# Input products of a two-layer recurrence moved from chunks of four steps into each step's own bank

**Trace summary.** One profiled execution on the slowest core, in us unless ns is written; L12 is line 12 of the kernel. 1 busy time (PEld: TensorE's weight loads), 2 busy tenths in 40 slices (PEclk: granted clock), 3 DMA queues, 4 the chain that ended last, 5 costly groups with the idle time before them and its releaser, 6 DMA issues.

```text
span 1129.0 us, 30231 instructions
## 1 busy us (share of the span) xinstructions
PE 945.2 (84%) x11135; PEld 746.9 (66%) x11166; DVE 833.2 (74%) x2366; ACT 569.3 (50%) x1295; POOL 306.8 (27%) x490
## 2 busy tenths in 40 slices
PE   4999689999999999999998985958687787887875
PEld 2453378888888888888887765925475655655643
DVE  1657467777777777777778558765858999999995
ACT  0221354545454555454554472048855676676664
POOL 0000044322333332223333000580001333333332
PEclk8999899999999999999999997968868999999998
DMA  9110000000000000000000121002000000000001
GB/s 365 43 37 1 0 3 21 2 1 0 0 0 0 0 0 0 0 1 0 0 3 2 69 82 29 1 1 113 1 1 1 8 12 19 18 10 19 18 12 38
DMA packets 7597, 26.19 MB, mean 23 GB/s; under 512 B 881, under 2 KB 5233, under 8 KB 5745
## 3 DMA queue, kind: packets, MB, share of 16 engines
q1 hardware_dynamic: 7536, 25.38, 6.1%
HBM read 21.18 MB, written 4.19 MB: 22 GB/s over the span
## 4 chain that ended last, share of the span: by engine, by line
DVE 32%; PE 27%; ACT 18%; issue 14%; DMA 2%; DVEq 2%; POOL 2%; ACTq 1%; SPq 0%
ACT area_s L566 6%; ACT area_x L532 5%; DVE area_s L626 4%; PE bank L497 4%; DVE h L642 4%; ACT tc L571 3%; PE bank L203 3%; DVE area_x L1473 3%; DVE shi L645 3%; PE bank L188 3%; PE bank L447 2%; PE bank L827 2%; POOL h L1104 2%; DMA area_x<-in_lowu 2%; PE bank L1278 2%
## 5 line engine op out<-in xcount | busy, mean ns | idle before, releaser
L566 ACT ACTIVATE area_s<-area_s 128x256 f32<-128x256 f32 x256 | 103.7, 417 | 220.0 <-DVE area_s L626 218.2
L447 PE MATMUL bank<-shi,area_h 128*128 128x64 f16 x4032 | 160.0, 193 | 17.4 <-DVE shi L645 17.0
L447 PEld LDWEIGHTS bank<-shi,area_h 128*128 128x128 f16 x4032 | 140.5, 98 | 37.6 <-DVE shi L645 29.4
L626 DVE SCALAR_TENSOR_TENSOR area_s<-bank,mx,area_x 128x256 f32<-128x256 f32 x252 | 110.7, 476 | 29.1 <-PE bank L447 18.2
L497 PE MATMUL bank<-res,area_w 128*128 (+1 forms) x512 | 118.3, 384 | 7.2 <-DVE res L662 7.2
L497 PEld LDWEIGHTS bank<-res,area_w 128*128 128x128 f32 x512 | 94.8, 190 | 20.9 <-issue 9.3
L489 PE MATMUL bank<-area_w 128*128 (+1 forms) x768 | 95.9, 276 | 8.9 <-ACT area_x L532 5.7
L497 PE MATMUL bank<-area_s 128*128 128x256 f32 x384 | 94.1, 388 | 10.0 <-POOL area_s L1613 9.9
L447 PE MATMUL bank<-slo,area_h 128*128 128x64 f16 x2016 | 100.7, 193 | 0.0
L642 DVE SCALAR_TENSOR_TENSOR h<-area_s,tc 128x128 f32 (+1 forms) x128 | 44.5, 347 | 71.2 <-ACT tc L571 71.2
L489 PEld LDWEIGHTS bank<-area_w 128*128 128x128 f16 x768 | 72.9, 99 | 22.3 <-issue 10.8
(11 more groups left out here) (217 smaller groups left out, 1995.5 us busy)
## 6 DMA issues: line engine op xcount, KB each, us to landing
res<-in_xt SPq DMA_DIRECT2D x2, 2048.0 KB, 14.0
out_xt<-res SPq DMA_DIRECT2D x16, 256.0 KB, 2.5
area_w<-in_wqkv SPq DMA_DIRECT2D x1, 3072.0 KB, 10.4
area_w<-in_wh SPq DMA_DIRECT2D x2, 1024.0 KB, 12.3
area_w<-in_wx SPq DMA_DIRECT2D x2, 1024.0 KB, 23.4
area_s<-in_wsm SPq DMA_DIRECT2D x1, 1024.0 KB, 5.4
area_x<-in_lowv SPq DMA_DIRECT2D x1, 1024.0 KB, 7.3
area_x<-in_lowu SPq DMA_DIRECT2D x1, 1024.0 KB, 17.9
```

Of the source, the lines that this page charges most:

```text
L447: mm = pe.matmul(gps[l][half][:, b * N:(b + 1) * N], w[l][:, k, col], s_[l][:, k, :], start=(start and w is ws[0] and b == 0 and k == 0), ...
L566: act.activation(gat[l][:, v, :], pre[l][:, v, :], ACT.Tanh).then_inc(sg(f"tanh{ab}{l}"), 1)
L626: dve.scalar_tensor_tensor(pre[l][:, v, :], gps[l][half][:, 0:PB // 2 * N].rearrange("p (b n) -> p b n", n=N), inv, xv[:, v, :], ALU.mult, ...
```

**Timings so far.**

- time, median of 3: 1126.79 us (1124.63 to 1129.4)
- the profiled execution: 1130.88 us, its span 1129.0 us
- granted clock over the span: 0.952
- PE busy: 945.2 us, 84%
- DVE busy: 833.2 us, 74%
- ACT busy: 569.3 us, 50%
- POOL busy: 306.8 us, 27%
- PE busy from 300 to 450 us: 139.48 of 150 us, granted clock 1.00
- L626 DVE, add of products and inputs: x252, mean 476 ns
- L566 ACT, tanh of half the gates: x256, mean 417 ns
- L571 ACT, tanh of the cell: x128, mean 310 ns
- L642 DVE, new state: x128, mean 347 ns
- L489 PE, layer 0's input products: x768, busy 95.9 us

**Computes.**

```python
x = x + tanh(gelu(lowrank(x) + x @ W.T + bias + cond) @ weight @ aux1 @ aux2 + b0)
x = x + mix_ffn(lstm(x, h0=cond, Wx, Wh, b))         # "layer 0", then F
x = x + attention(lstm(x, h0=cond, Wx, Wh, b))       # "layer 1", then routed attention
x = x + bitlinear_ffn(gated_scan(cond, x))

def lstm(x, h, Wx, Wh, b):                           # 64 steps, c starts at 0
    a = x[t] @ Wx + b + h @ Wh                       # 256 x 1024 each; gates i, f, o, g
    c = sigmoid(f) * c + sigmoid(i) * tanh(g);  h = sigmoid(o) * tanh(c)

def mix_ffn(h):                                      # h_prev: the state one step earlier
    r = sigmoid((mu_r * h + (1 - mu_r) * h_prev) @ W_r.T)
    k = (mu_k * h + (1 - mu_k) * h_prev) @ W_k.T
    return r * (relu(k) ** 2 @ W_v.T)
```

**Patch.** The input products of each step are accumulated straight into the step's own PSUM bank, where the recurrent products are added later: one bank per layer and step parity, 512 columns wide. A matmul with 32 rows puts the bias in. On TensorE the order within a step is: recurrent products of layer 0, a part of F, recurrent products of layer 1, then the input products of the next step of both layers. The tanh reads the bank with a scale. X1 and X2 are no stages any more (18 slots instead of 19). X2 and F are half-precision products in three parts too, so the weights and the inputs `res`, the mixed states and the squares are split into high (ScalarE) and low (VectorE) parts. Mixing moves from GpSimd to VectorE, squaring to ScalarE. The scales are powers of two from bounds (sums of absolute values on ScalarE) taken in the first stage, and the initial state goes through the same recurrent products. In the first stage, inputs are loaded per group.

```diff
+            def x_part(l, c, s):
+                t = CT * c + s
+                if not isinstance(t, int) or t >= 2:
+                    pe.wait_ge(sg(f"tanhB{l}"), t - 1)
...
+                pe.matmul(gbank(l, s)[:], brow[l][0:32], bind[l][0:32].rearrange("p b n -> p (b n)"),
+                          start=True, stop=False)
+                if s == 0:
+                    pe.wait_ge(sg(("x1_split", "x2_split")[l]), c + 1)
...
+                for half in range(2):
+                    mm = products(l, s, half, ((wxh[l], src(0)), (wxl[l], src(0)), (wxh[l], src(1))))
+            def slot(q):                                   # on TensorE
+                st = stages(q)
+                for s in range(CT):
+                    if st["S1"] is not None:
+                        h_part(0, st["S1"], s)
+                    if st["F"] is not None and s in (1, 2):
+                        f_part({1: "k", 2: "r"}[s], st["F"])
+                    if st["S2"] is not None:
+                        h_part(1, st["S2"], s)
+                    if st["F"] is not None and s == 2:
+                        f_part("v", st["F"])
+                    if st["S1"] is not None and s + 1 < CT:
+                        x_part(0, st["S1"], s + 1)
+                    elif has_next(st["S1"]):
+                        x_part(0, st["S1"] + 1, 0)
+                    if st["S2"] is not None and s + 1 < CT:
+                        x_part(1, st["S2"], s + 1)
+                    elif s + 1 == CT and st["F"] is not None:
+                        x_part(1, st["F"], 0)
```

On ScalarE and VectorE each step is split in two (gates and cell, then state), with a piece of F's work in the inner place between them and another behind:

```diff
+            def inner(q, s, l):                            # ScalarE
...
+                    if (s, l) == (0, 1):
+                        mix_high("k", f)
+                    if (s, l) == (1, 0):
+                        mix_high("r", f)
...
+                    if (s, l) == (3, 1):
+                        act.wait_ge(sg("x2_done"), f + 1)
+                        x_high(1, f)
+                if (s, l) == (2, 0) and has_next(st["S1"]):
+                    x_high(0, st["S1"] + 1)
+            def inner(q, s, l):                            # VectorE
...
+                if (s, l) == (0, 0):
+                    difference(f)
+                if (s, l) == (0, 1):
+                    mix("r", f, 0)
+                if (s, l) == (3, 0):
+                    gate_v(f)
+            def outer(q, s, l):                            # VectorE
...
+                    if (s, l) == (0, 0):
+                        mix("k", f, 0)
+                        mix("k", f, 1)
+                    if (s, l) == (0, 1):
+                        mix_low("k", f)
+                        mix("r", f, 1)
+                    if (s, l) == (1, 0):
+                        mix_low("r", f)
+                    if (s, l) == (2, 0):
+                        key_low(f)
+                    if (s, l) == (3, 0):
+                        residual(f)
+                    if (s, l) == (3, 1):
+                        x_low(1, f)
+                if (s, l) == (2, 1) and has_next(st["S1"]):
+                    x_low(0, st["S1"] + 1)
```

Loads of the first stage:

```diff
-            sp.dma_start(wsm[:, 0:4], a["wsm"][:, 0:4]).then_inc(ld["w0"], 16)
-            sp.dma_start(lowv, a["lowv"]).then_inc(ld["low"], 16)
-            for k in range(KB):
-                sp.dma_start(res[:, k, :], a["xt"][:, k, :]).then_inc(ld["x"], 16)
-            sp.dma_start(lowu, a["lowu"]).then_inc(ld["low"], 16)
+            group(0)
+            sp.dma_start(wsm[:, 0:1], a["wsm"][:, 0:1]).then_inc(ld["wd"], 16)
+            sp.dma_start(wsm[:, 1:4], a["wsm"][:, 1:4]).then_inc(ld["w0"], 16)
+            group(1)
```

More of the change, by code:

```diff
@@ L129, in build @@
         bank = [ctx.enter_context(nc.psum_tensor(f"bank{j}", [P, 512], F32)) for j in range(8)]
-        gps = [[bank[4], bank[5]], [bank[6], bank[7]]]
-        ld = {k: sem(f"loaded_{k}") for k in ("x", "low", "small", "w0", "w1", "wx0", "wx1", "wh0", "wh1")}
+        ld = {k: sem(f"loaded_{k}") for k in ("small", "wd", "w0", "w1", "wx0", "wx1", "wh0", "wh1")}
+        ldg = [sem(f"loaded_group{g}") for g in range(NG)]
         S = {}
@@ L154, in build, with premultiply @@
         BO, LNG, LNB, B3, ALPHA = 24, 26, 28, 30, 32
+        PIECES = [(slice(0, D), 1), (slice(D, 2 * D), 0), (slice(2 * D, G4), 1)]
         def l0_pe(pe):
-            pe.wait_ge(ld["w0"], 16)
-            for j in range(KB):
-                for k in range(KB):
[L162 to L172, removed]
+            def premultiply(dst, lhs, rhs):
+                for j in range(KB):
+                    for k in range(KB):
+                        last = pe.matmul(dst[:, j * D:(j + 1) * D], lhs[:, k, j * P:(j + 1) * P], rhs[:, k, :],
+                                         start=(k == 0), stop=(k == KB - 1))
+                last.then_inc(sg("m_ps"), 1)
             def low(g):
+                pe.wait_ge(ldg[g], 32)
                 if g >= 1:
@@ L178, in low @@
                 for k in range(KB):
-                    mm = pe.matmul(bank[2][:], lowv[:, k, g * P:(g + 1) * P], gcols(k, g),
+                    mm = pe.matmul(bank[2][:], lowv[:, g, k, :], xin[:, g, k, :],
                                    start=(k == 0), stop=(k == KB - 1))
@@ L191, in dense @@
                 for j in range(KB):
-                    pe.matmul(bank[3 + j][:], lowu[:, g, j * P:(j + 1) * P], zm[:],
+                    pe.matmul(bank[3 + 3 * j][:], lowu[:, g, j * P:(j + 1) * P], zm[:],
                               start=False, stop=True).then_inc(sg("y_done"), 1)
@@ L205, in ffn, with bound_products @@
                     mm.then_inc(sg("f0_done"), 1)
+            def bound_products(n, rhs):
+                for j in range(KB):
+                    for k in range(KB):
+                        mm = pe.matmul(bank[7][:, 2 * n + j:2 * n + j + 1], wabs[n][:, k, j * P:(j + 1) * P],
+                                       rhs[:, k:k + 1], start=(k == 0), stop=(k == KB - 1))
+                mm.then_inc(sg("bound_ps"), 1)
             low(0)
+            pe.wait_ge(ld["wd"], 16)
             dense(0)
+            pe.wait_ge(ld["w0"], 16)
+            premultiply(bank[0], a1, wa)
+            low(1)
+            pe.wait_ge(sg("m_copied"), 1)
+            premultiply(bank[1], p1t, a2)
+            dense(1)
             for g in range(NG):
-                if g + 1 < NG:
+                if 1 <= g < NG - 1:
                     low(g + 1)
@@ L241, in mask_z1, with add_row @@
                    .then_inc(sg("z1_masked"), 1)
-            mask_z1(0)
-            for g in range(NG):
+            def add_row(g):
                 for j in range(KB):
@@ new lines, in l0_dve @@
+            mask_z1(0)
+            add_row(0)
+            dve.wait_ge(sg("m_ps"), 1)
+            dve.tensor_copy(flat3(p1t), bank[0][:]).then_inc(sg("m_copied"), 1)
+            mask_z1(1)
+            dve.wait_ge(sg("m_ps"), 2)
+            dve.tensor_copy(flat3(mm0), bank[1][:]).then_inc(sg("m_copied"), 1)
+            for g in range(NG):
+                if 1 <= g < NG - 1:
+                    mask_z1(g + 1)
+                behind_mask(g)
+                if g + 1 < NG:
+                    add_row(g + 1)
+                behind_row(g)
+                residual(g)
@@ new lines, in bias_turn, with bias_rows, state_high @@
+        def bias_turn(pe, l):
+            pe.wait_ge(sg("bias"), 12 * l + 12)
+            pe.transpose(bank[7][0:32, 0:P], bpart[l], ident).then_inc(sg("bias_t"), 1)
+        def bias_rows(dve, l):
+            dve.wait_ge(sg("bias_t"), l + 1)
+            dve.tensor_copy(brow[l][0:32], bank[7][0:32, 0:P]).then_inc(sg("bias_rows"), 1)
+        def state_high(act):
+            act.wait_ge(sg("bound"), SCALES)
+            for l in range(2):
+                act.activation(shi[l][:], cond[:], ACT.Identity, scale=s_cond).then_inc(sg("split_hi"), 1)
@@ L284, in power_of_two, with state_low, gbank @@
+        def state_low(dve):
+            for l in range(2):
+                dve.wait_ge(sg("split_hi"), split_at("cond", l))
+                dve.scalar_tensor_tensor(slo[l][:], cond[:], s_cond, shi[l][:], ALU.mult, ALU.subtract)\
+                   .then_inc(sg("split_lo"), 1)
+        def gbank(l, s):
+            return bank[4 + 2 * l + s % 2]
         def power_of_two(dve, l, n):
@@ L355, in first_state @@
-        def first_state(pe, l):
-            pe.wait_ge(sg("wh_halved"), 3 * l + 3)
-            pe.wait_ge(sg("init"), 7)
-            if l:
-                pe.wait_ge(sg("g0"), l)
-            for b in range(PB):
-                for k in range(KB):
-                    mm = pe.matmul(bank[7][:, b * N:(b + 1) * N], stage[:, k, b * P:(b + 1) * P], cond2[:, k, :],
-                                   start=(k == 0), stop=(k == KB - 1))
-            mm.then_inc(sg("g0_done"), 1)
         def stages(q):
@@ L405, in wave_slots, with has_next @@
+            return {n: v if 0 <= v < NC else None for n, v in dict(S1=q, F=q - 1, S2=q - 2).items()}
+        def has_next(c):
```

(120 more changed lines are left out.)

680 lines of the change are left out of this document (360 added, 320 removed).

**Predicted.** The prediction took most of the recurrence to be bounded by TensorE together with its waits. From 1127 us it added 28 for the slots and took off 10, 6 and 4, giving 1135 us, range 1098 to 1168.

**Outcome.** Change in run time: +9.4%.

The changed kernel takes 1232.81 us (median of 4 runs, 1230.52 to 1234.14), the kernel before 1125.71 us on the same chip: the ratio is 1.0944, with a 95% interval of 1.091 to 1.0979. The profiled execution took 1233.63 us with a span of 1231.8 us.

The account below looks back on a forecast made before the run.

Parts of the forecast that it names:

- Direction: Whole kernel: slower by over 0.5% with chance 0.52, within 0.5% 0.15, faster by over 0.5% 0.33.
- TensorE gains nothing: Recurrence slot of four steps of both layers: matmuls take 27.9 us before and 28.1 us after the change.
- The new chain: Second layer's first input products of a chunk wait for v, residual, ScalarE copy, last state, low half: 3.4 us per slot.
- The waits for the low half of the squares or the key: Recurrence slot: the key's low half and the squares add 1.5 us.
- address registers about 1: Recurrence slot: addresses from registers add about 1 us.
- 34 us per slot, 14 slots: Recurrence: each slot goes from 32.2 to 34 us, over 14 slots, about +28 us.
- The first stage: Start of the kernel: starting on a group saves about 10 us, fewer input products before the first step 6 us.
- Lone steps: Steps of one layer alone: they save their add after the tanh's wait, a few us, counted as 4.
- The way to the other side: Recurrence: GpSimd leaves, VectorE no longer slowed hides the chain; slot 31 us, kernel near 1096 us; no own chance given.

**Why the prediction was right and wrong.**

The main cause of the loss of 107 us is two standstills of TensorE per slot of four steps, with slow matmuls behind them. One is the start of each pass of the loop, whose code is brought in again (3.1 to 3.9 us). The other is the second layer's input products, which now wait for the feed-forward (3.4 us). With the loop written out alone the changed kernel's span fell from 1231.8 to 1153.5 us. With the second layer's input taken early alone it fell to 1154.1 us, and with both to 1091.9 us. The two kernels with the early input leave the feed-forward's sum out of it, so they show what the wait costs and are no versions to use.

**Direction.** "Slower" was forecast with a chance of 0.52 and came, but at 1233 us, far above 1135 and above the range that ended at 1168.

**TensorE gains nothing.** The prediction added up the matmuls of a slot to 27.9 us before and 28.1 us after. The balance was right, both sums were 2 us too small: TensorE was busy for 29.9 us of a slot before, and for 30.1 us of a slot of the changed kernel with its loop written out. Before, the sum took durations of weight loads for the float32 matmuls (1.60 us for 8, where the matmuls took 1.81 from one group to the next). After, the input products of a layer and step measured 1.83 us with their bias row, not 1.65, which is 1.5 us a slot. With both standstills taken away the slot took 31.1 us, of which 1.07 us are waits; the kernel before with its loop written out took 30.1 us a slot. So even then the recurrence was no faster, and the gain left was that of the first stage.

**The new chain.** It forecast a stall of 3.4 us per slot, because v, residual, high half, state and low half follow each other before the second layer's input products. The trace has 3.38 us, with VectorE's low half as the releaser, and 2.99 us with the loop written out. This mechanism was right. The waits for the low half of the squares or the key were forecast at 1.5 us and were 0.96 us. With the loop written out the slot took 34.2 us. That it meets the 34 us of the forecast is partly luck: 1 us of the 34 was for the loop's registers, and the input products' missing 1.5 us stood against it.

**The step that failed: "address registers about 1".** The prediction gave the loop 1 us per slot, for addresses from registers, and took a pass of the loop to run as straight code does. A loop slot took 41.0 us. Each of 11 returns to the loop's start made TensorE stand still for 3.1 to 3.9 us, in a stretch in which the clock was granted at 0.76 to 0.80. Matmuls in it took up to twice their time: 2.81 us instead of 1.57 us for 48. Standstill and slow matmuls make 7 us per slot more than in straight code (41.0 against 34.2 us). The body has 812 matmuls with their weight loads, where a pass before had 488 records of matmuls; instruction traffic went from 39 to 147 packets. With the body cut to 428 matmuls (two of three partial products of the inputs and one of the recurrence left out) the standstill was gone and traffic was 33 packets. When the kernel before got two slots into a pass, 976 records, it had a standstill of 1.1 to 1.6 us at all four returns, and 83 packets. The diff shows this growth: per slot, 384 narrow matmuls for inputs and 8 for the bias took the place of 48 + 32 wide ones. These had taken about 12.4 us; the narrow ones take 14.6.

The Trainium skill, in "Runtime: NRT & Kernel Launch", section "Instruction fetch mechanics", says that a taken branch whose target isn't in the window held near the engine forces a fetch before execution goes on. The runs agree on the branch: in a loop, standstill and code traffic come and go together (147 packets and 11 of 11 returns with 812 matmuls; 33 packets and none with 428; no traffic in the two passes without a standstill), while straight code brought in 118 packets without one. They differ on the window. The Trainium skill gives it in that section as two pages of code, of 256 instructions each. The body of 488 matmuls and as many weight loads is larger than that, and returned without standstill, at 0 GB/s of DMA traffic from 300 to 450 us. Here the measurement decides.

A second step failed too: **"34 us per slot, 14 slots"** let the ends of the recurrence cost no more than its middle. From first to last state it took 132.5 us longer, where 24 had been forecast (28 less the 4 of the lone steps). With the loop written out it still took 580.3 us, 57.7 more than before. About 34 us of the loss lie before and behind the loop. One place shows a part of it: where the feed-forward begins, TensorE waits 2.25 us for the low half of the squares, with layer 0's next step behind it in its order, and that step's state comes 10 us after the one before (137.2 and 147.1 us). The rest of the 34 us wasn't taken apart.

**The clock.** The prediction had no term for it. Where TensorE stood still for 3.38 and then 3.40 us, the matmuls behind each ran slowly, at a granted clock of 0.50 behind the first. Behind a lone standstill of 2.99 us, with the loop written out, they didn't in 10 of 12 slots, and did in two. In the changed kernel's slots outside the loop they did behind lone ones of 2.98 to 4.80 us. So a standstill of this length may or may not bring the low clock, and where it does it costs more than its own time; what decides wasn't tried. The Trainium skill, in "TensorE: Matmul & The Clock Gate", Part 1, says that the clock follows how busy the array has been; the windows agree, 1.00 where it was busy 25.04 of 26 us and 0.76 where it was busy 4.30 of 8 us.

**The first stage.** The forecast was 16 us less up to the first step; it was 31.5 us less until the first state. The first group's products started 15.3 us earlier (7.55 instead of 22.81 us), where about 10 had been counted. The forecast had TensorE waiting until then, but 7.6 us of that time were matmuls that multiply the stage's weights with each other, and these only moved. From there to the end of the stage's last matmul it took 92.5 us instead of 103.4: the float32 products of the initial state (2 x 3.7 us) are gone, and the last group no longer ran slowly (3.67 instead of 6.68 us). From there to the first state it took 7.9 us instead of 13.3. Both are the traces of before and after, read side by side; no experiment took this apart.

**Lone steps.** A few us were expected from the add that no longer follows the products. The steps were 4.1 to 5.3 us apart, against 4.2 in the first ones before: nothing came. The add is gone (0.48 us behind the last product). But the tanh of the first half, which had run beside the products and the add of the second, now waits for the last product too, and both halves together take 0.84 us behind it instead of 0.42.

**The way to the other side.** It named a slot of 31 us and 1096 us, if VectorE hid the chain. With the chain and the loop's cost taken away the slot was 31.1 us and the time 1093.74 us. That the times meet is partly luck: the first stage gave 31.5 us where 16 were counted, and the recurrence took 521.3 us against 522.6 in the kernel before, so it gained almost nothing. The condition wasn't met either: VectorE's load fell from 833 to 758 us, but the low half still stands behind the state in its order, and came too late.

**What to carry to other kernels.**

Before wide matmuls in a loop are cut into many narrow ones of the same total time, count the instructions of the body: the time of the matmuls can stay nearly the same and the loop still lose 7 us per pass, as here, because its code is brought in again. The instruction packets on the profile's page show it: here 147 with the loop against 118 with everything written out. Written out, the kernel showed at once what belonged to the loop. When work moves to the end of a chain, add the chain up op by op against the work that covers it, as here (3.4 us forecast, 3.38 and 2.99 measured). Do it for the first and last slots too, where less work covers it, and look up the granted clock behind each standstill.

**What the runs showed of the hardware.**

- A loop of 488 matmul records on TensorE had no standstill on its return, and one of 428 in the changed kernel had none either. One of 812 matmuls had 3.1 to 3.9 us in 11 of 11 returns, and one of 976 records, wide float32 ones among them, 1.1 to 1.6 us in 4 of 4. Where between 488 and 812 it begins wasn't tried.
- The standstill isn't always there: with 812 matmuls and no late input it came in 9 of 11 returns, at 3.9 to 4.4 us. Two passes began without it, and in them the DMA traffic was 0 GB/s.
- The changed kernel with its loop written out brought in 118 packets of instructions, with no standstill at a slot's start. With the loop it brought in 147.
- 48 matmuls of 64 columns, with a weight load each, took 1.41 us at the high clock, 29 ns each, whether the moving operand came from registers' addresses or not.
